# The down weights of a gated FFN scaled on the chip, and their product summed in PSUM

### What does this kernel compute?

```python
# x: 2048 x 512; single-head attention with 128 columns; FFN 512 -> 1792 -> 512
def dequant(q, s, g=128):            # q: int4 values [out, in], s: [out, in // 128]
    return (q.reshape(O, In // g, g) * s[:, :, None]).reshape(O, In)
xn = layernorm(x)
s  = softmax(q @ k.T / sqrt(128)) @ v @ Wo + bo        # q, k, v = xn @ Wqkv + bqkv
h  = silu(xn @ dequant(gate).T) * (xn @ dequant(up).T)
y  = h @ dequant(down).T
out = x + s * silu(y)
```

### What was edited?

The 4 x 14 scale columns of down are brought to a power of two, turned by TensorE into rows, split into a bfloat16 and a float16 part, stored to DRAM and read back by two DMAs that copy them to all partitions. VectorE multiplies the down weights by both parts. A down product is then three 16-bit products instead of two, and all 14 tiles add up in two PSUM banks, from which SiLU reads with one scale per output. All down products come after the attention, six tiles behind gate and up; four more gate/up pairs stand in the attention in place of the down ones. GpSimd adds the last gate and up group of 13 tiles instead of 6. The ring of score banks goes from 5 to 3, that of FFN banks from 6 to 4. Weight loads are requested earlier, the remaining gate and up parts on semaphores of their own.

```diff
-S_RING = 5
+S_RING = 3
-F_RING = 6
+F_RING = 4
-POOL_ADDS = 6
+POOL_ADDS = OT - 1
+Y_LAG = 6
...
 # SyncE's queue
+            sp.dma_start(down_rows[0].bitcast(BF16), rows_hi[:]).then_inc(s["rows_stored_hi"], 16)
+            sp.dma_start(down_rows[1], rows_lo[:]).then_inc(s["rows_stored_lo"], 16)
+            sp.wait_ge(s["gate_landed"], 16)
+            sp.wait_ge(s["rows_stored_hi"], 16)
+            sp.dma_start(down_hi[:].rearrange("p t h -> p (t h)"),
+                         down_rows[0].bitcast(BF16).rearrange("k p -> (k p)").partition_broadcast(P)
+                         ).then_inc(s["down_hi_landed"], 16)
+            sp.wait_ge(s["rows_stored_lo"], 16)
+            sp.dma_start(down_lo[:].rearrange("p t h -> p (t h)"),
+                         down_rows[1].rearrange("k p -> (k p)").partition_broadcast(P)
+                         ).then_inc(s["down_lo_landed"], 16)
...
 # GpSimd
             load_weights(gate16[:, :, first], gate_q[:, :, first], "gate_landed")
+            load_weights(up16[:, :, first], up_q[:, :, first], "up_landed")
             split_q()
             normalise_group(3)
-            load_weights(up16[:, :, first], up_q[:, :, first], "up_landed")
+            load_weights(gate16[:, :, rest], gate_q[:, :, rest], "gate_rest_landed")
+            load_weights(up16[:, :, rest], up_q[:, :, rest], "up_rest_landed")
             split_k(1)
             normalise_group(4)
+            load_weights(down16[:], down_q, "down_landed")
...
 # VectorE
+            def dequantise_down(tile):
+                if tile == 0:
+                    dve.wait_ge(s["down_landed"], 16)
+                    dve.wait_ge(s["down_hi_landed"], 16)
+                    dve.wait_ge(s["down_lo_landed"], 16)
+                nc.vector.tensor_tensor(down_lo[:, tile, :], down16[:, tile, :], down_lo[:, tile, :], ALU.mult
+                                        ).then_inc(s["down_lo_made"], 1)
+                dve.wait_ge(s["down_lo_made"], tile + 1)
+                nc.vector.tensor_tensor(down16[:, tile, :], down16[:, tile, :], down_hi[:, tile, :], ALU.mult
+                                        ).then_inc(s["down_hi_made"], 1)
...
+            def scale_down():
+                chain(nc.vector.reduce_max(down_max[:], down_col, AX_X, apply_absolute_value=True))
+                chain(nc.vector.tensor_scalar(down_max[:], down_max[:], 2.0 ** -60, None, ALU.max))
+                chain(nc.vector.tensor_scalar(down_fit[:].bitcast(I32), down_max[:].bitcast(I32),
+                                              0x7F800000, None, ALU.bitwise_and))
+                chain(nc.vector.tensor_scalar(down_fit[:].bitcast(I32), down_fit[:].bitcast(I32), -1.0,
+                                              DOWN_BITS, ALU.mult, ALU.add))
+                for j in range(HT):
+                    last = nc.vector.tensor_scalar(down_sc[:, :, j], down_col[:, j, :], down_fit[:, j:j + 1],
+                                                   None, ALU.mult)
...
+            scale_down()
             statistics(2)
             xn_lo(1)
+            split_rows()
             statistics(3)
...
-            def join_y():
...
+            for tile in range(4):
+                dequantise_down(tile)
+            accumulate(EARLY + 5)
+            make_h(1)
+            accumulate(EARLY + 6)
+            for tile in range(MAIN_T, OT):
+                accumulate(tile * HT + 1)
...
+                accumulate(tile * HT + 2)
+                if not added_by_pool(tile * HT + HT - 1):
+                    accumulate(tile * HT + 3)
+                for n in range(2):
+                    if 2 * (tile - MAIN_T) + n + 4 < OT:
+                        dequantise_down(2 * (tile - MAIN_T) + n + 4)
...
 # TensorE
+            def down(tile, j):
...
+                    pe.wait_ge(s["down_hi_made"], tile + 1)
+                for n, (w, a) in enumerate(((down16, 0), (down16, 1), (down_lo, 0))):
+                    last = nc.tensor.matmul(y_ps[j // 2][:, (j % 2) * OWN:(j % 2 + 1) * OWN],
+                                            w[:, tile, j * P:(j + 1) * P],
+                                            h16[:, tile // 2 % H_RING, a, tile % 2, :],
+                                            start=(tile == 0 and j % 2 == 0 and n == 0),
+                                            stop=(tile == OT - 1 and j % 2 == 1 and n == 2))
...
+            for tile in range(MAIN_T, OT):
+                for g in range(HT):
+                    gate_up(tile * HT + g)
...
+                    down(tile - Y_LAG, g)
...
 # ScalarE, at the end
-                act.wait_ge(*drained(("y", OT - 1, j)))
-                nc.scalar.activation(ysum[:, j, :], ysum[:, j, :], ACT.Silu).then_inc(s["final_silu"], 1)
+                act.wait_ge(s["y_done"], j // 2 + 1)
+                nc.scalar.activation(ysum[:, j, :], y_ps[j // 2][:, (j % 2) * OWN:(j % 2 + 1) * OWN],
+                                     ACT.Silu, scale=y_scale[:, j:j + 1]).then_inc(s["final_silu"], 1)
```

More of the change, by code:

```diff
@@ L62 @@
 INVERSE_BITS = float((127 + 127) << 23)
+DOWN_EXP = 10
+DOWN_BITS = float((127 + DOWN_EXP + 127) << 23)
 SPLITS = ((0, 0), (0, 1), (1, 0))
@@ L66, with tile_of, added_by_pool, drained_by_vector @@
 P_RING = 4
-S_RING = 5
+S_RING = 3
 PV_LAG = 4
 H_RING = 3
-Y_RING = 4
 G_RING = 3
-F_RING = 6
+U_RING = 4
+F_RING = 4
 WARM = 80
[L76 to L112, removed]
-POOL_ADDS = 6
[L114 to L136, removed]
+FIRST_T = 4
+EARLY = FIRST_T * HT
+AHEAD = EARLY + 2 * HT
+ALL = OT * HT
+Y_LAG = 6
+POOL_ADDS = OT - 1
+MAIN_T = AHEAD // HT
+def tile_of(pair):
+    return pair // HT, pair % HT
+def added_by_pool(pair):
+    tile, at = tile_of(pair)
+    return at == HT - 1 and tile < POOL_ADDS
+def drained_by_vector(pair):
+    return pair % HT != 0 and not added_by_pool(pair)
+DVE_PAIRS = [pair for pair in range(ALL) if drained_by_vector(pair)]
+ACT_PAIRS = [pair for pair in range(ALL) if not drained_by_vector(pair)]
+def build(nc, x, xT, wqkv, wo, columns, gate_q, up_q, down_q, down_rows, outT):
     with ExitStack() as ctx:
@@ L152, in build @@
         up_dq = sb("up_dq", [P, OT, HT], F32)
-        down_dq = sb("down_dq", [P, HT, OT], F32)
+        down_max = sb("down_max", [P, HT], F32)
+        down_fit = sb("down_fit", [P, HT], F32)
+        down_unfit = sb("down_unfit", [P, HT], F32)
+        y_scale = sb("y_scale", [P, HT], F32)
+        down_sc = sb("down_sc", [P, OT, HT], F32)
+        rows_hi = sb("rows_hi", [OT * HT, P], BF16)
+        rows_lo = sb("rows_lo", [OT * HT, P], F16)
+        down_hi = sb("down_hi", [P, OT, HID], BF16)
+        down_lo = sb("down_lo", [P, OT, HID], F16)
         wqkv32 = sb("wqkv32", [P, HT, 3 * D], F32)
@@ L235, in build, with drained, produced, ffn_out @@
         x_landed = [ctx.enter_context(nc.semaphore(f"x_landed_{c}")) for c in range(NG)]
[L237 to L248, removed]
+        def drained(pair, n=1):
+            if drained_by_vector(pair):
+                return s["dve_drained"], 2 * DVE_PAIRS.index(pair) + n + 1
+            return s["act_drained"], 2 * ACT_PAIRS.index(pair) + n + 1
+        def produced(pair):
+            return s["gu_product"], pair + 1
+        def ffn_out(pair, n):
             held = ffn_ps[(pair - AHEAD) % F_RING]
             if pair < AHEAD:
-                held = bank[7] if pair % 2 == 0 else bank[6] if pair < EARLY else bank[5]
-            return held[:, half * OWN:(half + 1) * OWN]
+                held = bank[7] if pair % 2 == 0 else bank[6] if pair < EARLY else bank[3]
+            return held[:, n * OWN:(n + 1) * OWN]
         def xT_at(t):
@@ L360, in load_weights @@
                 pool.dma_start(dst, src).then_inc(s[landed], 16)
[L362 to L373, removed]
+            first, rest = slice(0, FIRST_T * P), slice(FIRST_T * P, INNER)
             def h_lo(u):
@@ L423, in _ @@
                     add_gate_up(3)
[L426 to L437, removed]
+                if kp == 6:
+                    add_gate_up(4)
+            add_gate_up(5)
+            h_lo(1)
+            for tile in range(MAIN_T, POOL_ADDS):
+                add_gate_up(tile)
+                if tile % 2:
+                    h_lo(tile // 2 - 1)
+            h_lo(PAIRS - 2)
             pool.wait_ge(s["residual_landed"], 16)
@@ new lines, in drain @@
+            def drain(pair):
+                tile, at = tile_of(pair)
+                act.wait_ge(*produced(pair))
+                for n, (ring, scales) in enumerate(((g32, gate_dq), (u32, up_dq))):
+                    if added_by_pool(pair):
+                        if tile >= U_RING:
+                            act.wait_ge(s["gu_added"], 2 * (tile - U_RING) + n + 1)
+                        dst = gu_part[:, tile % U_RING, n, :]
+                    else:
+                        if tile // 2 >= G_RING:
+                            act.wait_ge(s["h_ready"], tile // 2 - G_RING + 1)
+                        dst = ring[:, tile // 2 % G_RING, tile % 2, :]
```

(199 more changed lines are left out.)

213 lines of the change are left out of this document (48 added, 165 removed).

### What did one profiled run look like?

The page is one execution under the profiler, slowest core; times in us unless marked ns, Lnnn a source line. Parts: engine busy times, 40 slices in busy tenths (PEclk is TensorE's granted clock), DMA queues, the critical chain, the costliest instruction groups (busy, mean ns, idle before and its releaser), DMA issues. The chain is left out here.

```text
span 137.8 us, 2788 instructions; the slowest of 8 cores (131.2 to 137.8 us)
## 1 busy us (share of the span) xinstructions
PE 104.7 (76%) x974; PEld 86.5 (63%) x974; DVE 100.4 (73%) x219; ACT 79.1 (57%) x164; POOL 80.3 (58%) x90
## 2 busy tenths in 40 slices
PE   6943939987939999999791399988995959545700
PEld 6943927965729598599580389977884838332400
DVE  0049279997954585598499124998889999999963
ACT  3003145695516388369971056986896969646740
POOL 6004436599587008080599014996596969696490
PEclk9999595999995999999999569999999999998555
DMA  2999995009460795599999000000000000000004
GB/s 67 200 273 303 362 287 208 9 0 146 51 112 0 114 166 110 78 156 129 168 162 208 17 5 0 5 0 0 2 0 0 5 2 0 0 5 0 0 0 155
DMA packets 6302, 12.07 MB, mean 88 GB/s; under 512 B 272, under 2 KB 2960, under 8 KB 6160
## 3 DMA queue, kind: packets, MB, share of 16 engines
q0 software_dynamic: 2256, 5.51, 26.2%
q1 hardware_dynamic: 3088, 5.24, 12.0%
q10 hardware_dynamic: 944, 1.14, 3.4%
HBM read 16.87 MB, written 0.52 MB: 126 GB/s over the span
## 5 line engine op out<-in xcount | busy, mean ns | idle before, releaser
L371 POOL TENSOR_TENSOR ysum<-ysum,y_part 128x1024 f32<-128x1024 f32 (+1 forms) x13 | 27.0, 2075 | 3.6 <-ACT y_part L524 2.8
L1100 PE MATMUL bank<-xnT,gate 128*128 128x256 f16 x112 | 21.4, 272 | 7.7 <-DVE u L750 4.6
L1100 PE MATMUL bank<-h,down 128*128 128x256 f16 x112 | 17.9, 295 | 9.2 <-DMA down<-down_q 5.0
L524 ACT ACTIVATE y_part<-bank,down_dq 128x256 f32<-128x256 f32 x44 | 18.0, 478 | 8.7 <-PE bank L1100 8.7
L750 DVE SCALAR_TENSOR_TENSOR g<-bank,gate_dq,g 128x256 f32<-128x256 f32 x36 | 17.2, 477 | 6.2 <-PE bank L1100 4.3
L1100 PE MATMUL bank<-xnT,up 128*128 128x256 f16 x112 | 21.6, 274 | 0.0
L1100 PEld LDWEIGHTS bank<-h,down 128*128 128x128 f16 x112 | 11.2, 105 | 12.9 <-issue 5.2
L750 DVE SCALAR_TENSOR_TENSOR u<-bank,up_dq,u 128x256 f32<-128x256 f32 x36 | 17.0, 473 | 0.0
L1100 PEld LDWEIGHTS bank<-xnT,gate 128*128 128x128 f16 x112 | 10.1, 97 | 11.1 <-DVE u L750 5.9
L681 DVE BATCH_NORM_STATS2 bn<-x_rows 128x6 f32<-128x512 f32 x16 | 9.9, 678 | 8.5 <-DMA x_rows<-x 8.5
L970 PE MATMUL bank<-ident,x_rows 128*128 128x128 f32 x64 | 10.2, 304 | 6.8 <-POOL x_rows L311 4.1
(11 more groups left out here) (122 smaller groups left out, 204.8 us busy)
## 6 DMA issues: line engine op xcount, KB each, us to landing
x_rows<-x SPq DMA_DIRECT2D x3, 1024.0 KB, 17.5
down<-down_q POOLq DMA_DIRECT2D x1, 1792.0 KB, 17.7
gate<-gate_q POOLq DMA_DIRECT2D x1, 1280.0 KB, 11.9
up<-up_q POOLq DMA_DIRECT2D x1, 1280.0 KB, 13.4
x_rows<-x SPq DMA_DIRECT2D x2, 512.0 KB, 9.4
wqkv<-wqkv ACTq DMA_DIRECT2D x1, 768.0 KB, 9.8
x_res<-xT SPq DMA_DIRECT2D x1, 512.0 KB, 13.8
gate<-gate_q POOLq DMA_DIRECT2D x1, 512.0 KB, 5.6
```

What stands on the lines that cost most here:

```text
L371: nc.gpsimd.tensor_tensor(ysum[:, js[0]:], ysum[:, js[0]:], y_part[:, tile % Y_RING, js[0]:], ALU.add).then_inc(s["y_added"], 1)
L524: nc.scalar.activation(dst, ffn_out(item), ACT.Copy, scale=scale).then_inc(s["act_drained"], 1)
L1100: last = nc.tensor.matmul(ffn_out(item), w, moving, start=(part == 0), stop=(part == 1))
```

### How long did it take before?

| | before |
|---|---|
| median of 3 runs | 138.58 us (137.28 to 139.47) |
| the profiled execution | 139.55 us, span 137.8 us on the slowest core |
| spans of the eight cores | 131.2 to 137.8 us |
| TensorE, VectorE busy | 104.7 us (76%), 100.4 us (73%) |
| ScalarE, GpSimd busy | 79.1 us (57%), 80.3 us (58%) |
| DMA | 12.07 MB |

### Faster or slower?

Change in run time: +3.3%.

The changed kernel takes 142.5 us (median of 4 runs, 142.06 to 142.62), the kernel before 138.32 us beside it: a ratio of 1.033, 95% interval 1.0255 to 1.0407. It is slower by about 4 us, where some 6.5 us less were forecast.

A forecast was written before the change was run, and what follows sets the result against it. The prediction took VectorE to bound the late stage, at 38 us against TensorE's 34. Its terms summed as 138.6 - 5 + 2.5 - 3 - 1 = about 132 us, between 126.5 and 138.5.

The forecast's parts named there:

- the late stage: Stage behind the attention: VectorE's work falls from 41 to 38 us, TensorE has 34; VectorE stays the limit, gain 3 us.
- the prediction's four terms: Attention wait 5 us gained, scaling and splitting 2.5 us lost, late stage 3 us gained, end 1 us gained.
- strongest way to slower: GpSimd's small adds hold up VectorE's 28 multiplications, 33 us instead of 14: about 151 us, half held up 141.5; slower 0.12.
- The attention's wait: In the attention, TensorE's 4.95 us wait for the down weights before the first down product goes: about 5 us gained.
- The early scaling: Scaling and splitting the factors adds about a dozen small operations and waits on an almost full VectorE: 2.5 us lost.
- a late landing of the copies: Copies of the scales landing late would act in the same place as held-up multiplications; no size of its own given.
- The tail: At the kernel's end the scaled sum goes straight from PSUM into the SiLU: about 1 us saved.

### Why was the prediction wrong?

**The main cause.** The kernel became slower, 142.5 us against 138.3, because VectorE multiplies the down weights by their scales, 28 times, in the stretch in which TensorE depends on it. Without these multiplications, and all else kept, the kernel took 133.6 us, a ratio of 0.96 to the kernel before instead of 1.033, and the stage behind the attention took 42.2 us instead of 52.3. That this time lies near the 132 us forecast is luck: the forecast had the multiplications in it, and without them its own sum would have come to about 128 us, with TensorE's 34 us setting the late stage.

**The step that failed** is the late stage. The prediction added up each engine's work there, 38 us for VectorE (41 before) and 34 for TensorE, let the larger sum set the time, and so expected a gain of 3 us. From the last score product of the attention to the last down product the kernel before took 46.8 us (83.59 to 130.4), the changed one 52.3 (82.75 to 135.0): 5.4 us lost, by far the largest miss of the prediction's four terms. VectorE's work in the stage did fall by about 3 us, from 44.0 to 40.9, and yet the stage became longer. Two things were wrong in the step.

First a size. The multiplications were taken at 0.5 us each, 14 us; they took 17.8. Alone one takes 0.42 us; twelve of the 28 stood beside GpSimd's work and took 0.83 to 1.38. With GpSimd's adds cut to one column in the late tiles they took 12.7 us, and the kernel came to a ratio of 0.995. The prediction had named this as its strongest way to slower, with 141.5 us if half of them are held up; it gave slower a chance of 0.12. It put half of them held up at about 23.5 us in all, so that 141.5 lies so near the 142.5 measured is luck in part: the rest of the loss came from the waits below. The cost could have been read from the trace before, where VectorE's products of SiLU and up took 1.27 to 2.38 us beside GpSimd's adds and 0.69 us alone. GpSimd took over the last group of seven more tiles in the same change, and so the helper slowed the work that it was to make room for. The Trainium skill, "SBUF — State Buffer", section "SBUF: two separate sides", says that a VectorE operation with two SBUF inputs and a GpSimd operation that reads SBUF exclude each other for a whole instruction. The trace agrees: multiplications of 0.42 us took 0.83 to 0.85 beside adds of 0.73 to 0.91, and one that kept its 0.41 us stood beside an add that took 1.00 us instead of 0.73, while accumulations with one input in PSUM stayed at 0.47 to 0.48 throughout.

Second the rule itself. The larger of two engines' sums is the time only where both work at once. Here VectorE came first: TensorE waited 3.45 us for a block of eight multiplications, ran at the lower clock for 3.4 us behind it (granted clock 0.50), and waited another 4.5 us in six places for accumulations. Then TensorE came: when VectorE had ended its last accumulation at 128.2 us, 6.8 us of down products remained, because down follows gate and up at a distance of six tiles. With the block's eight multiplications left out and the other twenty kept, the stage took 47.6 us instead of 52.3, and the kernel came to about 0.98 (two executions). Without all 28 TensorE worked 34.3 of 36.1 us, just the 34 us of the prediction. And moving the multiplications to later places, the same in number, made it worse: 148.6 us, with TensorE waiting 10.7 us for weights. So VectorE's load alone doesn't set the stage's time; it also counts how far VectorE's results run ahead of TensorE.

**The attention's wait**, forecast to go for 5 us, brought 1.4. The wait for the down weights (4.95 us) went, and one of 2.98 us for the remaining up weights came, whose pairs had been moved forward. Over the eight cores the old wait was 3.2 to 5.1 us and the new one 1.8 to 5.4. The up weights were requested at 38.8 us, 15 us earlier than before, but shared the DMA engines with the two copies of the scales, 3.67 MB, and landed 34.6 us later, at 73.4 us instead of 67.3 before. Without the copies they landed after 21.0 us, TensorE did not wait for them, and the kernel took 140.2 us, a ratio of 1.007. The prediction had put a late landing of the copies down as a danger; it was the weights that the copies made late.

**The early scaling**, forecast at 2.5 us, was right in size where it acts: the product of keys behind it starts 2.75 us later (26.71 to 29.46 us). But only 0.56 us of that was left at 66 us, since a wait behind it took up the rest: TensorE's first wait for the up weights was 1.28 us instead of 2.23, and the products that follow did not fall to the lower clock (eight transpositions took 1.04 us instead of 1.91).

**The tail**, forecast to be 1 us shorter, is 1.7 us shorter: from the last product to the end of the span 5.7 us instead of 7.4. The SiLU straight from PSUM works as described.

The four make the spans: 0.6 - 1.4 + 5.4 - 1.7 = 2.9 us, from 137.8 to 140.7.

The third down product was a small part: with two products the kernel took 140.6 us, a ratio of 1.014.

What was not tried: a kernel with the multiplications finished before the late stage. For the down weights that needs another order of the transfers, as they land at 83.8 us. Nor was the change tried with GpSimd's adds back at six tiles, or with rings as long as before; all runs have the shorter rings, so how much these add to TensorE's waits stays open.

### What carries over to other kernels?

Adding busy times engine by engine and taking the larger finds the limit of a stage only if the engines can run side by side. Look for what one engine does in a block ahead of a result that the other waits for, and for what is left to the other when the first is done; both are added to the sum. Preparing weights on an engine that also drains the product was paid twice here, in its time and in the other engine's waits, and moving it next to its use was no remedy. When work goes to a helper engine, price the helper's neighbours with the helper running.

### What did the runs show of the hardware?

- A multiplication of 128x512 16-bit values in SBUF took VectorE 0.42 us alone and, in twelve of twenty cases in the late stage, 0.83 to 1.38 us beside GpSimd's operations. GpSimd's side stretches too: its add of 128x256 took 0.73 us in many places and 0.90 to 1.18 beside VectorE's.
- Two transfers of 1,792 KB that copy one row of scales to all partitions delayed a weight load of 1,280 KB from 21.0 to 34.6 us to landing.
- After TensorE's wait of 3.45 us its products ran at full clock for 0.6 us and then at the lower level (granted clock 0.50) for about 3.4 us, from 91.2 to 94.6 us; the wait's price was larger than its length.
